# Waits in POOL's scatters, on the masks of the second order and the columns of the first sort

## The chip, the cores and the metric

The kernel runs on one core of a Trainium2 chip. The metric is the time of one execution on the device, in microseconds (us). TensorE (PE), VectorE (DVE), ScalarE (ACT), POOL (GpSimd) and SP (SyncE) run side by side and meet through semaphores: an instruction raises one when it is done, and an engine waits until one has reached a number.

## The reference, cut to what matters

A graph layer with 6250 nodes of 256 features and 106250 edges (50000 random pairs in both directions, and a loop at each node). The layer normalizes the nodes, adds a two-step hypergraph convolution and a linear attention, and then a mixture of eight experts. What the change touches is ahead of the convolution, whose sums run over the edges:

```python
def _hconv(x, W, b, src, dst, n):
    xt = x @ W
    ...
    m = jax.ops.segment_sum(xt[src], dst, num_segments=n) * Binv[:, None]
    out = jax.ops.segment_sum(m[dst], src, num_segments=n) * Dinv[:, None]
    return out + b
```

Two convolutions, each with two such sums, make four passes over all edges. A pass gathers one row for each edge and adds it to the sum of the edge's target. For that the edges are needed in two orders: sorted by `dst` (order 0, for passes 0 and 2) and by `src` (order 1, for passes 1 and 3).

## The kernel before

**Names.** Nodes are cut into NB = 49 blocks of P = 128. The edges lie in SBUF as EC = 832 columns of 128. A sorted order has up to NC = 832 chunks of 128 edges; U = 16 columns make a turn.

**Counting an order.** For order `o`, VectorE's `histogram(o)` writes one mask for each block (L881: which edges belong to block b) into a ring of MR = 4, and TensorE multiplies each into the counts (L1446); VectorE waits for TensorE before it overwrites a mask, two masks to a release. `carries(o)` turns the counts into starting places, with one exchange with TensorE. `positions(o)` then writes the 49 masks again; TensorE ranks the edges within each block (L1465, L1466) and VectorE puts the ranks into `pos` (L920). Each mask raises `s_mask` by one, so this counter goes to 4 x 49: order 0's histogram and positions, then order 1's. In `positions(1)` TensorE also transposes a block of normalized nodes (L1494) and multiplies it with the first weights (L1501); ScalarE copies both (L681, L683), TensorE waits for the copy before it goes to the next block, and SP stores the results.

**The first sort.** With places known, order 0 is sorted in two ways at once. The first 384 columns (SC_FROM = 24 turns) go through DRAM: POOL's `scatter(i, h)` issues one indirect DMA for each column (L603), which writes 128 words of four bytes to their places in `scattered_d`. The two semaphores `s_sc[h]` take turns every 16 columns, and a batch waits until the batch two before it has landed. The other 448 columns are sorted by products: VectorE makes two one-hot tiles for each column (L1018, L1019), ScalarE scales one (L688, L689) and raises `s_ohs[0]`, and TensorE adds four products (L1516). VectorE may be 16 columns ahead and gets a release from TensorE every four.

**The order of the work.** VectorE's program is `keys(0)`, `histogram(0)`, `carries(0)`, `positions(0)`, the places of the first 384 columns (which let the scatters start), the statistics of the normalization, then `keys(1)`, `histogram(1)`, `carries(1)`, `positions(1)`, fields and chunk numbers, the 448 columns, and `unpack(0)`, which joins the two parts. `unpack(0)` waits for TensorE's sums and for SP's read-back of `scattered_d` (L433, L434), which waits for all scatters. Behind its scatters POOL waits for several things, clears the first accumulator (L620, a memset) and runs `gather_pass(0)`, which starts when `unpack(0)` is done.

**The passes.** `gather_pass(p)` issues one indirect DMA for each of 831 chunks (L595) into a ring; once the ring is full it waits before each gather for VectorE's sum of an earlier chunk (L1095, counted in `s_acc`). TensorE multiplies a chunk with its one-hot tile (L1595). Pass 0 also carries the columns of the second sort. After pass 3 come the dense second weights, the normalization and the experts.

Of the kernel before, what the change touches and what calls it, by code (L numbers as in the profile page):

```python
# [48 lines left out]
def gps_layer(nc, x, src, dst, gnn_w1, gnn_b1, gnn_w2, gnn_b2, gnn_a, wqkv, wout, bout,  # L49
# [9 lines left out]
    NB = -(-N // P)  # L59
# [69 lines left out]
    with ctx:  # L129
# [3 lines left out]
        def sem(name):  # L133
            return ctx.enter_context(nc.semaphore(name))
# [96 lines left out]
        def column(o, f, c):  # L231
# [78 lines left out]
        s_mask, s_hist, s_nch, s_first, s_carry, s_rank, s_put = [  # L310
            sem(n) for n in ("s_mask", "s_hist", "s_nch", "s_first", "s_carry", "s_rank", "s_put")]
        s_oh, s_ohs = [[sem(f"{n}{o}") for o in range(2)] for n in ("s_oh", "s_ohs")]
# [29 lines left out]
        s_yl = [sem(f"s_yl{k}") for k in range(2)]  # L342
        sort_from = (SC_FROM, 0)
        N_CONST = 15
        XG0 = 4 * (NAG // AS) * AG * 16
        N_VEC = 4 * 16
        N_FW = 8 * 16
# [43 lines left out]
        def _(sp):  # L391
# [131 lines left out]
            for k in range(ER):  # L523
                sp.wait_ge(s_g[k], XG0 + 16 * (NCE // ER + 1))
            sp.wait_ge(s_ge, NCE + 1)
# [11 lines left out]
        def _(pool):  # L537
# [58 lines left out]
                                          bass.IndirectOffsetOnAxis(idx[p % 2][:, c:c + 1], 0)).then_inc(s_g[c // AG % AS], 16)  # L596


            def scatter(i, h):
                if i:  # L600
                    pool.wait_ge(s_sc[h], i * (U * 16))
                for c in range((2 * i + h) * U, (2 * i + h + 1) * U):
                    gp.indirect_dma_start(scattered_d, bass.IndirectOffsetOnAxis(ln["place"][:, c:c + 1], 0),  # L603
                                          ln["edge"][:, c:c + 1], None).then_inc(s_sc[h], 16)

# [4 lines left out]
            for i in range(SC_TURNS):  # L610
                for h in range(2):
                    scatter(i, h)
# [241 lines left out]
        def _(dve):  # L854
# [124 lines left out]
            dve.wait_ge(s_edges, 64)  # L979
            dve.wait_ge(s_const, N_CONST)  # L980

# [452 lines left out]
        def _(pe):  # L1434
            MM, TR = nc.tensor.matmul, nc.tensor.transpose
            pe.wait_ge(s_const, N_CONST)

# [330 lines left out]
            def turn_x(k, count):  # L1768
                pe.wait_ge(s_g[k % ER], XG0 + count)
                for kt in range(KT):  # L1770
                    m = TR(PS[:, k % 2, kt * P:(kt + 1) * P], fe["xg"][:, k % ER, kt * P:(kt + 1) * P], ident[:, :])
                m.then_inc(s_t1e, 1)
# [53 lines left out]
```

## Time and profile before

| | us |
|---|---|
| median of 3 runs | 7225.45 |
| lowest and highest run | 7224.84, 7228.71 |
| the profiled execution, device time | 7247.44 |
| its span, first to last instruction | 7245.7 |
| POOL busy, share of the span | 3836.9 (53%) |
| of it the 3324 gathers (L595) | 3203.2 |
| of it the 384 scatters (L603) | 383.0 |

The profile is of one execution. Its page gives the busy time of each engine and the waits before instructions; "remote" and "another core or an unknown queue" mean that the profile has no instruction that ended the wait, and "issue" that the engine waited for nothing that the profile shows. The gathers fill the time from 1102.8 us to about 6420 us. The scatters lie between 140.4 and 651.3 us.

### The profile page before, as it was taken

To read this page: it belongs to the slowest core of one execution; us is meant where nothing else is said; L and a number is where in the kernel's file an instruction comes from. 1 tells how busy PE (TensorE), PEld (TensorE's weight loads), DVE (VectorE), ACT (ScalarE), POOL (GpSimd) and SP (SyncE) were. 2 spreads that over 40 slices of the span, in tenths; PEclk is the share of its full clock that TensorE was granted. 3 is DMA by queue.
4 is the path that set the end of the run, shared out by engine and by line. 5 is a ranking of instruction groups with operands and counts; after the bars stand their busy time and mean duration, and the time that the engine had idled before them with its cause. 6 is when DMAs were issued, how large, how long until landed. Compare 5 with 4: busy or idle time off the path is not lost.

```text
span 7245.7 us, 69161 instructions
## 1 busy us (share of the span) xinstructions
PE 4230.0 (58%) x16858; PEld 2805.5 (39%) x16859; DVE 3550.3 (49%) x11329; ACT 1263.8 (17%) x3299; POOL 3836.9 (53%) x3969
## 2 busy tenths in 40 slices
PE   3113896888888646665653544444344544455995
PEld 1002553555555434443432433333233333344663
DVE  6002775666666545554545444444444443357233
ACT  0001783444444200000001000000000000002332
POOL 3774004666666356666653666666456666620442
PEclk8556998999999878888877777777667766676997
DMA  3002101222222323333322344443423233332114
GB/s 99 1 6 66 39 1 58 86 86 86 87 87 87 95 76 95 93 94 90 95 82 91 115 119 119 118 119 115 132 76 90 87 90 89 90 109 72 60 63 142
DMA packets 322697, 616.76 MB, mean 85 GB/s; under 512 B 79717, under 2 KB 199097, under 8 KB 321849
## 3 DMA queue, kind: packets, MB, share of 16 engines
q0 software_dynamic: 182400, 464.97, 22.1%
q1 hardware_dynamic: 127932, 133.60, 5.6%
q10 hardware_dynamic: 12028, 14.28, 0.6%
q8 instruction: 141, 2.31, 0.1%
q14 instruction: 196, 1.60, 0.1%
HBM read 525.55 MB, written 87.01 MB: 85 GB/s over the span
## 4 chain that ended last, share of the span: by engine, by line
PE 34%; another core or an unknown queue 25%; DVE 22%; issue 14%; DVEq 2%; DMA 1%; POOL 1%; ACT 1%; SPq 0%; ACTq 0%; PEldq 0%; PEld 0%; POOLq 0%
PE PS L1595 14%; DVE rowset L1095 12%; PE PS L1516 9%; PE PS L1777 3%; PE PS L1801 3%; DVE ohg L1104 2%; PE PS L1633 2%; DVE region L1019 1%; DVE ohg L1099 1%; DVEq L1086 1%; PE PS L1794 1%; DVE region L920 1%; DMA rowset<-ye_d 1%; PE PS L1671 1%
## 5 line engine op out<-in xcount | busy, mean ns | idle before, releaser
L595 POOL DMA_INDIRECT rowset<-table,idx x3324 | 3203.2, 964 | 2114.3 <-DVE rowset L1095 1044.9
L1595 PE MATMUL PS<-rowset,ohg 128*128 x7040 | 2200.6, 460 | 2195.3 <-DVE rowset L1095 1398.9
L1095 DVE TENSOR_TENSOR rowset<-rowset,PS 128x257 f32 (+1 forms) x3520 | 1478.4, 420 | 2505.4 <-remote 1580.1
L1595 PEld LDWEIGHTS PS<-rowset,ohg 128*128 128x128 f32 x7040 | 1539.0, 230 | 2819.2 <-issue 2572.5
L1104 DVE TENSOR_SCALAR ohg<-iota,dl 128x128 f32<-128x128 f16 x2640 | 780.7, 296 | 87.3 <-issue 87.2
L1516 PE MATMUL PS<-region 128*128 128x416 f16 x3328 | 697.6, 355 | 0.0
L688 ACT ACTIVATE region<-region 128x128 f16<-128x128 f16 x832 | 334.1, 402 | 739.8 <-DVE region L1019 502.1
L603 POOL DMA_INDIRECT scattered_d<-rowset x384 | 383.0, 997 | 139.5 <-issue 127.9
L1516 PEld LDWEIGHTS PS<-region 128*128 128x128 f16 x3328 | 338.5, 102 | 287.3 <-issue 47.1
L1018 DVE TENSOR_SCALAR region<-iota_c,region 128x832 f16<-128x832 f16 x832 | 380.9, 458 | 22.7 <-issue 22.4
L1516 PE MATMUL PS<-rowset,region 128*128 128x416 f16 x1792 | 320.3, 340 | 9.1 <-ACT region L689 9.1
L689 ACT ACTIVATE region<-region 128x128 f16<-128x128 f16 x832 | 320.9, 386 | 0.0
L717 ACT ACTIVATE rowset<-z 128x1799 f32<-128x1799 f16 x21 | 34.3, 1687 | 1317.1 <-DVE rowset L1095 1317.1
L1018 DVE TENSOR_SCALAR rowset<-iota_c,region 128x832 f16<-128x832 f16 x448 | 203.5, 454 | 74.9 <-PE PS L1516 74.6
L1516 PEld LDWEIGHTS PS<-rowset,region 128*128 128x128 f16 x1792 | 174.6, 97 | 155.1 <-ACT region L689 10.0
L1446 PE MATMUL PS<-rowset 128*128 128x416 f16 x196 | 59.2, 458 | 293.5 <-issue 190.1
L729 ACT ACTIVATE region<-PS 128x1024 f32<-128x1024 f32 x49 | 50.1, 1023 | 964.1 <-PEq L1440 714.2
L920 DVE COPY_PREDICATED region<-rowset,PS 128x832 f32<-128x832 uint16 x98 | 107.4, 1096 | 225.4 <-remote 204.4
L1019 DVE TENSOR_SCALAR region<-iota_h,region 128x128 f16<-128x128 f16 x832 | 215.2, 259 | 0.0
L651 POOL DMA_INDIRECT ye_d<-rowset,fs x108 | 106.3, 984 | 197.9 <-DVE fs L1394 140.7
L1777 PE MATMUL PS<-region,ohg 128*128 x436 | 206.9, 597 | 0.0
L1801 PE MATMUL PS<-rowset 128*128 x864 | 204.1, 379 | 0.0
(322 smaller groups left out, 3575.7 us busy)
## 6 DMA issues: line engine op xcount, KB each, us to landing
rowset<-table,idx POOLq DMA_INDIRECT x3324
table<-rowset SPq DMA_DIRECT2D x21, 896.0 KB, 5.3
region<-xt_d SPq DMA_DIRECT2D x98, 128.0 KB
rowset<-ye_d SPq DMA_DIRECT2D x12, 1024.0 KB, 7.4
xpad_d<-rowset SPq DMA_DIRECT2D x1, 6272.0 KB, 20.7
xn_d<-rowset SPq DMA_DIRECT2D x49, 128.0 KB
xt_d<-rowset SPq DMA_DIRECT2D x49, 128.0 KB
table<-rowset SPq DMA_DIRECT2D x49, 128.0 KB
```

Source lines behind the costliest of these rows:

```text
L595: gp.indirect_dma_start(rowset[:, at + c % ring, 0:F], None, tables[p], bass.IndirectOffsetOnAxis(idx[p % 2][:, c:c + 1], 0)).then_inc(s_g ...
L603: gp.indirect_dma_start(scattered_d, bass.IndirectOffsetOnAxis(ln["place"][:, c:c + 1], 0), ln["edge"][:, c:c + 1], None).then_inc(s_sc[h] ...
L688: A(ohv[:, k % RING, 0, :], ohs[o][:, k % RING, :], ACT.Copy, scale=column(o, 2, c))
L689: A(ohv[:, k % RING, 1, :], ohs[o][:, k % RING, :], ACT.Copy, scale=column(o, 3, c)).then_inc(s_ohs[o], 1)
L1018: TS(ohc[o][:, k % RING, :], iota_c[:, 0:NC], column(o, 0, c), None, ALU.is_equal)
L1019: TS(ohs[o][:, k % RING, :], iota_h[:, :], column(o, 1, c), None, ALU.is_equal).then_inc(s_oh[o], 1)
L1095: TT(a, a, chunk_sum(p, k), ALU.add).then_inc(s_acc[p], 1)
L1104: m = TS(ohg[:, k % U, :], iota_1[:, :], dl[p % 2][:, i * U + k:i * U + k + 1], None, ALU.is_equal)
L1516: m = MM(PS[:, 2 * f + h, 0:HC], ohv[:, k % RING, f, :], ohc[o][:, k % RING, h * HC:(h + 1) * HC], start=False, stop=False)
L1595: m = MM(chunk_sum(p, k), ohg[:, k, :], rowset[:, ds(slot_of[k], 1), 0:width(p)].rearrange("p a f -> p (a f)"), start=True, stop=True)
L1777: m = MM(PS[:, 2 + k % 2, :], xT[:, k % 2, kt * P:(kt + 1) * P], fr["w1"][:, ds(e, 1), kt, :].rearrange("p a f -> p (a f)"), start=kt == 0 ...
L1801: m = MM(PS[:, 6 + k % 2, 0:F], fe["hT"][:, k % 2, t * P:(t + 1) * P], fa_["w2"][:, ds(es[k], 1), t, :].rearrange("p a f -> p (a f)"), sta ...
```

## The change

`scatter` calls a new function, `let_pass(c)`, before each of its indirect DMAs. For columns 32 to 55 it waits on `s_mask` for the masks of the second order's histogram, two more with each column. For columns 56 to 125 it waits for the masks of the second order's positions, seven more with ten columns. For columns 126 to 139, as for 0 to 31, it waits for nothing. From column 140 on it waits on `s_ohs[0]` for the columns of the first sort by products, eight more with five scatters. Nothing else is changed.

```diff
--- before.py
+++ after.py
@@ -342,6 +342,7 @@
         s_yl = [sem(f"s_yl{k}") for k in range(2)]
         sort_from = (SC_FROM, 0)
         N_CONST = 15
+        MASKS_FROM, MASKS_TO, RANKS_TO, COLUMNS_FROM = 32, 56, 126, 140
         XG0 = 4 * (NAG // AS) * AG * 16
         N_VEC = 4 * 16
         N_FW = 8 * 16
@@ -596,10 +597,20 @@
                                           bass.IndirectOffsetOnAxis(idx[p % 2][:, c:c + 1], 0)).then_inc(s_g[c // AG % AS], 16)
 
 
+            def let_pass(c):
+
+                if MASKS_FROM <= c < MASKS_TO:
+                    pool.wait_ge(s_mask, 2 * NB + 2 * (c - MASKS_FROM) + 1)
+                elif MASKS_TO <= c < RANKS_TO:
+                    pool.wait_ge(s_mask, 3 * NB + (c - MASKS_TO) * 7 // 10)
+                elif COLUMNS_FROM <= c:
+                    pool.wait_ge(s_ohs[0], (c - COLUMNS_FROM) * 8 // 5 + 1)
+
             def scatter(i, h):
                 if i:
                     pool.wait_ge(s_sc[h], i * (U * 16))
                 for c in range((2 * i + h) * U, (2 * i + h + 1) * U):
+                    let_pass(c)
                     gp.indirect_dma_start(scattered_d, bass.IndirectOffsetOnAxis(ln["place"][:, c:c + 1], 0),
                                           ln["edge"][:, c:c + 1], None).then_inc(s_sc[h], 16)
```

## Rows read from the trace of the kernel before

**Rows 1.** The page's first line.

```profile
span 7245.7 us, 69161 instructions
```

**Rows 2.** Stretches: PE, PEld, DVE, ACT, POOL busy (xcount), PEclk, DMA share, GB/s.

```profile
206.00:430.00 224.00, 32.94 (x84) 8.40 (x82) 14.30 (x39) 0.00 (x0) 168.22 (x175) 0.50 0.02 0
...
461.00:677.00 216.00, 34.33 (x92) 19.60 (x92) 12.17 (x19) 8.61 (x22) 140.93 (x137) 0.55 0.06 14
677.00:750.00 73.00, 71.83 (x390) 55.16 (x391) 53.48 (x78) 45.15 (x119) 0.00 (x0) 0.96 0.64 212
...
767.00:1095.00 328.00, 318.89 (x1783) 173.66 (x1782) 246.57 (x896) 272.99 (x896) 8.94 (x1) 0.98 0.01 2
```

**Rows 3.** The chain in order of time, 100 to 1300 us: start, length, what.

```profile
192.72 280.99 another core or an unknown queue
...
658.30 19.13 another core or an unknown queue
...
777.12 308.91 PE PS L1516 x1728
...
1098.20 1.02 DVE region L1031
```

**Rows 4.** The scatters' line: duration in ns, first and last start.

```profile
L603 POOL DMA_INDIRECT scattered_d<-rowset x384: 954/958/1912, 140.4 to 650.3; - x192
```

**Rows 5.** Waits from 150 to 660 us: total, times, longest.

```profile
ACT rowset L683 <- remote: 296.3, 2, 281.0
```

**Rows 6.** VectorE in order of time: start, length, what, idle before.

```profile
28.36 1.23 DVE L881 TENSOR_SCALAR rowset<-region 128x832 f16<-128x832 f16 x4
...
48.96 1.02 DVE L891 TENSOR_TENSOR_SCAN region<-PS,iota_c 128x416 f32<-128x416 f32 x1 [0.69 <-PE PS L1446]
...
57.60 0.94 DVE L881 TENSOR_SCALAR rowset<-region 128x832 f16<-128x832 f16 x3
...
195.83 1.33 DVE L881 TENSOR_SCALAR rowset<-region 128x832 f16<-128x832 f16 x4 [1.50 <-DVE region L877]
...
216.13 0.83 DVE L881 TENSOR_SCALAR rowset<-region 128x832 f16<-128x832 f16 x2 [10.53 <-remote]
227.33 0.66 DVE L881 TENSOR_SCALAR rowset<-region 128x832 f16<-128x832 f16 x2 [10.37 <-remote]
...
445.03 1.02 DVE L891 TENSOR_TENSOR_SCAN region<-PS,iota_c 128x416 f32<-128x416 f32 x1 [16.42 <-remote]
...
460.85 1.14 DVE L881 TENSOR_SCALAR rowset<-region 128x832 f16<-128x832 f16 x3
...
751.55 0.59 DVE L969 CAST region<-region 128x832 int32<-128x832 f32 x1
...
766.57 9.61 DVE L1018 TENSOR_SCALAR rowset<-iota_c,region 128x832 f16<-128x832 f16 x1 [0.25 <-PEq L1510]
```

**Rows 7.** TensorE in order of time, second histogram.

```profile
208.45 0.87 PE L1446 MATMUL PS<-rowset 128*128 128x416 f16 x2 [0.53 <-remote]
216.57 1.57 PE L1446 MATMUL PS<-rowset 128*128 128x416 f16 x4 [7.24 <-issue]
```

**Rows 8.** POOL in order of time: two stretches of scatters, then a gather.

```profile
181.02 0.95 POOL L603 DMA_INDIRECT scattered_d<-rowset  x1 [0.30 <-issue]
...
606.91 1.21 POOL L603 DMA_INDIRECT scattered_d<-rowset  x1 [0.89 <-issue]
...
634.92 1.20 POOL L603 DMA_INDIRECT scattered_d<-rowset  x1 [0.90 <-issue]
...
1405.13 0.95 POOL L595 DMA_INDIRECT rowset<-table,idx  x1 [0.31 <-issue]
```

**Rows 9.** POOL's lines from 1250 to 2400 us.

```profile
L595 POOL DMA_INDIRECT rowset<-table,idx x749 | 761.6, 1017 | 387.9 <-issue 195.1 <-DVE rowset L1095 170.5 <-SPq L447 22.3
```

**Rows 10.** Gathers alone, a stretch of the third pass: POOL busy (xcount), PEclk, DMA.

```profile
4400.00:4550.00 150.00, 98.14 (x105) 0.74 0.40 117
```

**Rows 11.** Waits from 1250 to 2400 us.

```profile
DVE rowset L1095 <- remote: 201.5, 65, 5.8
```

## The prediction

> **What bounds the kernel now.** I read the slices of the page first, then the stretches from 140 to 1100 us, then the chain, then POOL, VectorE and TensorE in order of time, and last the gather passes as a second sight of the same thing. The execution is one long line of stages [rows 1]; the change touches the second of them, between the first order's positions and the first gather.
>
> In that stage VectorE, ScalarE and TensorE are nearly idle while POOL is busy: from 206 to 430 us VectorE works 14.3 of 224 us, from 461 to 677 us 12.2 of 216, and TensorE's granted clock is 0.50 (1.2 GHz) in the first of these [rows 2]. Right after the last scatter the same stages run at full speed [rows 2]: from 677 to 750 us 78 VectorE instructions, which are 39 masks and 39 puts, so 1.87 us for one block's pair; from 767 to 1095 us the columns. The chain says the same: 281 us from 192.7 us on belong to no engine, and the last such piece ends at 677.4 us, although the last scatter was issued at 650.3 [rows 3, 4]. ScalarE waits 296.3 us for something that the profile can't name [rows 5].
>
> What is late? The mask at 227.33 us waits for the products of the four masks before it in the ring, the last of which began at 208.45 us and took 0.87 us: 18.0 us from TensorE to VectorE. In the other direction nothing is late: the mask that began at 216.13 us is followed by its product at 216.57 [rows 6, 7]. So what TensorE releases comes late while POOL scatters back to back.
>
> Why? POOL starts a scatter every 1.26 us (0.958 us, then 0.30 us), yet the stretch from 606.91 to 634.92 us holds 20 of them, 1.40 us each, with POOL itself held at its ends [rows 4, 8]. From the first scatter at 140.4 us to the clearing at 677.4 us it is 537 us for 384, again 1.40 us. My reading, an inference: something behind POOL passes one indirect DMA per 1.40 us; POOL overfills it by 0.14 us with each, and TensorE's releases stand behind what is piled up.
>
> The gathers tell what pacing does. There POOL waits for VectorE's sums before each gather once the ring is full. 749 gathers take 1150 us, 1.535 us each, in the first pass, and 105 take 150 us, 1.43 us each, in a later one, so near the 1.40 [rows 9, 10], and the unnamed wait of VectorE's sums that remains is 201.5 us in 1150, at most 5.8 us at a time [rows 11].
>
> **The change part by part.** Nothing is removed; POOL gets a wait ahead of 24, 70 and 244 of the 384 scatters. The last of these 338 waits is satisfied at column 389 of 448, and no mask and no column waits for a scatter, so nothing can lock.
>
> The waits themselves: a gather that waits for a sum already done starts 1.25 us after the one before (0.95 us plus 0.31 us idle) [rows 8], no longer than without one: nothing each, on a queue that isn't the bound. Bound: one gap more, 0.30 us x 338 = 101 us, hidden wherever 1.40 us is the pace. I take nothing.
>
> Queued behind the waiting instruction are the later scatters, the memset of the first accumulator and the gathers; SP's read-back of the scattered edges waits for all of them, and VectorE's unpacking for that. A late scatter therefore costs only if the last one lands later than column 448.
>
> The first 32 scatters are free and run as before; number 32 was issued at 181.02 us, and the first second-order mask begins at 195.83 [rows 6, 8]. So the first wait binds, POOL stands still, and the pile (32 x 0.14 = 4.5 us) is gone before the masks start. From 195.8 us to the unpacking at 1098.2 us [rows 3] it is 902.4 us now. Term by term, before and after:
>
> Histogram: 195.8 to 445.0 is 249.2 us now. With POOL quiet the first order needed 28.4 to 49.0, 20.6 us [rows 6]. A scatter passes per two masks, 24 in all; at the paced 1.50 us (between 1.43 and 1.535) this is 36 us. Lower bound 20.6; upper 24 x 2.80 = 67 (each waits behind two).
>
> Carries: 445.0 to 460.9, 15.9 us now; 49.0 to 57.6, 8.6 us, when quiet [rows 6]. Two hops from TensorE at one service of 1.40 us: 11.4 us.
>
> Positions: 460.9 to 751.5, 290.6 us now. Quiet, a block takes 1.87 us. Each lets 1.43 scatters go (70 for 49), 2.0 us of service, and its TensorE to ScalarE hop may stand behind one of them: between half a service and a whole, 1.05 us, so 2.92 us x 49 = 143 us. Lower bound 70 x 1.40 = 98; upper (1.87 + 2.80) x 49 = 229.
>
> Fields and chunk numbers: 751.5 to 766.6, 15.1 us, unchanged; the 14 scatters without a wait run here.
>
> Columns: 766.6 to 1098.2, 331.6 us now, of which 9.5 us is VectorE's first column held under POOL's memset (9.61 us in place of 0.43) [rows 2, 6]. Undisturbed a column takes 0.715 us (1728 products in 308.9 us, four a column [rows 3]). Now 1.6 columns pass per scatter, 1.14 us, less than 1.40, so scatters set the pace: 243 steps x 1.50 = 364.5 us, then 59 columns x 0.715 = 42.2 us, 1 us to the unpacking, and the memset somewhere in the last columns, half of its 9.5 hidden by the 16 columns ahead: 412.7 us. Lower bound 243 x 1.40 = 340 for the first part. This stage gets 81 us longer: that is where part of the gain goes back, and the columns are what is late next.
>
> Sum after: 36 + 11.4 + 143 + 15.1 + 412.7 = 618.2 us against 902.4: 284 us less. The gather passes start earlier and are otherwise as before. The profiled execution took 7247.4 us, 22 us above the median of the three runs; the gain lies in none of what separates them, so 7225.4 - 284 = 6941 us.
>
> A mechanism that speaks against this: scatters now run under VectorE's columns, where VectorE is busy 246.6 of 328 us [rows 2]. If descriptors could only be written while VectorE rests, a scatter's 0.96 us would need 3.87 us. The gathers of the first pass, under the same column instructions, took 1017 ns on average against 958 for a scatter by itself [rows 4, 9]: 6% more, not four times. The Trainium skill's page "SBUF — State Buffer", section "SBUF: two separate sides", says that VectorE in its two-port modes locks GpSimd out of the shared ports, so that it can't write descriptors. By that rule the columns would stretch by the factor just given; the memset that held a VectorE column for 9 us agrees that there is a lock, the gathers don't agree that descriptors suffer much from it.
>
> **The rivals.** *Never empty* (0.20): every stage hides behind the service. 352 scatters x 1.40 = 493 us from 195.8, then 42.2 + 1 + 5: unpacking at 737, 361 us less, 6864 us. For it: a later pass keeps 1.43 us. Against: each block of the positions has a hop that nothing overlaps.
>
> *Pacing leaves the hops long* (0.14): POOL falls behind in the columns, since its thresholds come every 1.14 us and it needs 1.26, so it runs free again and piles up. With hops of 18.0 us and 16 columns ahead, a column takes 1.125 us: 438 + 48 = 486 us; with the upper bounds of the others (67 + 16 + 229 + 15) 813 us, 89 less, 7136 us. TensorE's clock falling to 1.2 GHz in the gaps belongs here.
>
> *Slower, by the columns alone* (0.04): TensorE's release comes once per 28.0 us, as in the late cycle [rows 8], for 16 columns: 1.75 us x 389 = 681, + 48; with the forecast's other terms (205.5) 934.5 us, 32 us more, 7257 us. It decides from 1.67 us a column on. Against: a POOL that must wait for columns empties the pile.
>
> *Slower, by the lock* (0.02): 243 x 3.87 = 940, + 48 + 205.5: 291 us more, 7517 us. Against it stand the 1017 ns.
>
> *No change* (0.03): the gain is eaten exactly. That the wait has no effect is excluded, as number 32 comes 15 us before its mask.
>
> **How the numbers follow.** The forecast has the remaining 0.57; its own range, from the bounds of positions (45 us down, 86 up) and of the paced columns (24 down), is 6872 to 7027 us. About 0.2% (14 us) either way is what a measurement can tell from no change. Faster: 0.57 + 0.20 + 0.14 = 0.91; same 0.03; slower 0.04 + 0.02 = 0.06. The range goes down to 6860, just below *never empty*, and up to 7085, through half of the long hops; it leaves out the rest of those, the slower ones and no change, 0.17 in all.
>
> **What would show it.** The second histogram ends by about 235 us and the positions by about 390; the scatters spread to about 770 us in place of 650, some 1.5 us apart where columns run, mean length about 1.0 us; the piece of the chain that belongs to no engine shrinks from 281 us to a few us at a time; unpacking at about 815 us; gather passes of the same length. Wrong if a block of the positions stays above 4 us or a column above 1.2 us (long hops), or if scatters themselves grow beyond 1.5 us (the lock).

## The result, and the profile after

The changed kernel takes 6929.85 us (median of 8 runs, 6921.39 to 6943.59) where the kernel before took 7225.59 us (8 runs beside it, 7218.88 to 7228.71). The ratio is 0.9594, interval 0.9583 to 0.9604: 296 us less, against the 284 us forecast. The profiled execution took 6933.84 us. The diff moves the gathers' line by 1 and the later ones by 11: gathers are L596, scatters L614, masks L892, puts L931, the columns' one-hots L1029 and L1030, ScalarE's scaling L699 and L700, the sort's products L1527.

The stretches of the second order's histogram, its positions and the columns that run beside scatters (PE, PEld, DVE, ACT, POOL busy (xcount), PEclk, DMA share, GB/s) stand against [rows 2]:

```profile
187.60:222.90 35.30, 24.79 (x98) 9.16 (x98) 16.87 (x50) 0.00 (x0) 24.73 (x25) 0.80 0.03 4
231.50:351.00 119.50, 99.49 (x486) 71.92 (x486) 67.34 (x99) 54.48 (x143) 73.30 (x76) 0.91 0.49 157
366.40:735.00 368.60, 314.51 (x1519) 155.15 (x1518) 225.55 (x773) 231.29 (x771) 233.75 (x239) 0.89 0.02 1
```

TensorE's granted clock was 0.50 in [rows 2]'s first stretch, where TensorE worked 32.9 of 224 us; in these three it is 0.80 to 0.91. The histogram had 249.2 us and has 35.3.

VectorE in order of time, to be held against [rows 6] (first mask of the second order, the scan behind the last, a column under POOL's memset, the unpacking):

```profile
187.58 1.23 DVE L892 TENSOR_SCALAR rowset<-region 128x832 f16<-128x832 f16 x4
...
222.86 1.02 DVE L902 TENSOR_TENSOR_SCAN region<-PS,iota_c 128x416 f32<-128x416 f32 x1 [1.07 <-PE PS L1457]
...
743.97 10.23 DVE L1029 TENSOR_SCALAR rowset<-iota_c,region 128x832 f16<-128x832 f16 x1 [5.31 <-remote]
...
797.26 1.02 DVE L1042 CAST region<-PS 128x832 f16<-128x832 f32 x1 [10.02 <-PEq L1451]
```

The scatters' line (durations in ns, first and last start, and what ended POOL's idle time before them) stands against [rows 4]:

```profile
L614 POOL DMA_INDIRECT scattered_d<-rowset x384: 952/958/1356, 140.4 to 741.2; - x192
...
  issue: 97.6, 303
  ACT region L700: 85.5, 58
  DVE rowset L892: 42.2, 22
```

The 384 scatters now take until 741 us and not 650, and POOL waits for masks 22 times and for columns 58 times. They don't cost more by the piece. In the chain (start, length, what), the piece of 281 us of [rows 3] is gone, and unnamed pieces before the unpacking are a few us long, as these:

```profile
171.44 8.41 another core or an unknown queue
...
241.76 3.80 another core or an unknown queue
...
721.50 5.16 another core or an unknown queue
```

The first gather is issued at 801.9 us and the last at 6098.5, where it was 1102.8 and 6419.4: 301 us lie ahead of the passes, 20 us in them, and the rest after them is 7 us longer. That adds up to the 314 us between the two profiled executions, 18 us more than between the medians. The 20 us can't be put down to the change: with free gathers the passes took 5284 us (first to last gather) in the run with nine columns to five scatters and 5313 us in the one with a large memset (both below).

### The profile page after: what moved, and what is told of

Same layout as the page of the kernel before. It is cut to its first block, busy times and chain, and to the rows that moved or that the text cites. A ratio compares the mean times of both kernels' runs of the same rounds, so it can differ in the third digit from the quotient of the medians.

```text
span 6932.1 us, 69182 instructions
## 1 busy us (share of the span) xinstructions
PE 4262.0 (61%) x16858; PEld 2818.5 (41%) x16859; DVE 3570.7 (52%) x11329; ACT 1259.6 (18%) x3299; POOL 3831.7 (55%) x3969
## 4 chain that ended last, share of the span: by engine, by line
PE 36%; DVE 24%; another core or an unknown queue 21%; issue 14%; DVEq 2%; DMA 1%; ACT 1%; POOL 1%; ACTq 0%; SPq 0%; PEldq 0%; PEld 0%; POOLq 0%
PE PS L1606 14%; DVE rowset L1106 12%; PE PS L1527 9%; PE PS L1788 3%; PE PS L1812 3%; DVE ohg L1115 2%; PE PS L1644 2%; DVE region L1030 1%; DVE ohg L1110 1%; DVEq L1097 1%; PE PS L1805 1%; DMA rowset<-ye_d 1%; DVE region L931 1%; PE PS L1457 1%
## 5 line engine op out<-in xcount | busy, mean ns | idle before, releaser
L596 POOL DMA_INDIRECT rowset<-table,idx x3324 | 3204.5, 964 | 2093.1 <-DVE rowset L1106 1034.4
L1527 PE MATMUL PS<-region 128*128 128x416 f16 x3328 | 695.5, 355 | 0.0
L614 POOL DMA_INDIRECT scattered_d<-rowset x384 | 376.5, 980 | 236.7 <-issue 97.6
L699 ACT ACTIVATE region<-region 128x128 f16<-128x128 f16 x832 | 334.0, 401 | 740.6 <-DVE region L1030 514.1
L1527 PEld LDWEIGHTS PS<-region 128*128 128x128 f16 x3328 | 338.4, 102 | 287.6 <-issue 47.1
L1527 PE MATMUL PS<-rowset,region 128*128 128x416 f16 x1792 | 366.1, 363 | 62.6 <-issue 54.4
L1029 DVE TENSOR_SCALAR region<-iota_c,region 128x832 f16<-128x832 f16 x832 | 379.5, 456 | 23.9 <-issue 23.9
L700 ACT ACTIVATE region<-region 128x128 f16<-128x128 f16 x832 | 321.0, 386 | 0.0
L1029 DVE TENSOR_SCALAR rowset<-iota_c,region 128x832 f16<-128x832 f16 x448 | 229.3, 512 | 152.9 <-remote 118.6
L1527 PEld LDWEIGHTS PS<-rowset,region 128*128 128x128 f16 x1792 | 182.5, 103 | 246.4 <-issue 114.6
L1030 DVE TENSOR_SCALAR region<-iota_h,region 128x128 f16<-128x128 f16 x832 | 216.8, 261 | 0.0
L699 ACT ACTIVATE region<-rowset,region 128x128 f16<-128x128 f16 x448 | 174.6, 390 | 158.1 <-DVE rowset L1030 135.5
L1812 PEld LDWEIGHTS PS<-rowset 128*128 128x128 f32 x864 | 164.2, 190 | 68.4 <-issue 51.7
```

The costliest lines, as they stand in the source:

```text
L596: gp.indirect_dma_start(rowset[:, at + c % ring, 0:F], None, tables[p], bass.IndirectOffsetOnAxis(idx[p % 2][:, c:c + 1], 0)).then_inc(s_g ...
L699: A(ohv[:, k % RING, 0, :], ohs[o][:, k % RING, :], ACT.Copy, scale=column(o, 2, c))
L700: A(ohv[:, k % RING, 1, :], ohs[o][:, k % RING, :], ACT.Copy, scale=column(o, 3, c)).then_inc(s_ohs[o], 1)
L1029: TS(ohc[o][:, k % RING, :], iota_c[:, 0:NC], column(o, 0, c), None, ALU.is_equal)
L1030: TS(ohs[o][:, k % RING, :], iota_h[:, :], column(o, 1, c), None, ALU.is_equal).then_inc(s_oh[o], 1)
L1527: m = MM(PS[:, 2 * f + h, 0:HC], ohv[:, k % RING, f, :], ohc[o][:, k % RING, h * HC:(h + 1) * HC], start=False, stop=False)
```

## The experiments

The first four ran on a chip on which the kernel before took 7308.14 us, the others beside 7220 to 7235 us. So they are compared by the ratio to the kernel before, run on the same chip; the changed kernel's is 0.9594.

### The change in two halves

*Masks alone*: the changed kernel without

```diff
-                elif COLUMNS_FROM <= c:
-                    pool.wait_ge(s_ohs[0], (c - COLUMNS_FROM) * 8 // 5 + 1)
```

> The changed kernel without the waits from column 140 on: the first 126 scatters are paced by the masks, the other 258 run free. Theory (a service passes one indirect DMA per 1.40 us, POOL overfills it at 1.26 us, and TensorE's releases stand behind the pile): the columns start at about 366 us as in the changed kernel, the scatters are through by about 711 us (258 x 1.40), and until then VectorE gets its release for 16 columns only every 20 to 28 us; 200 to 275 columns by then, the rest at 0.715 us: unpacking at 836 to 890 us, 6970 to 7025 us in all. Rival (16 columns of slack cover the late releases, the waits in the columns are worth nothing): columns at 0.8 us, unpacking at 725 to 770 us, 6860 to 6900 us, faster than the changed kernel's 6930.

*Columns alone*: without

```diff
-                if MASKS_FROM <= c < MASKS_TO:
-                    pool.wait_ge(s_mask, 2 * NB + 2 * (c - MASKS_FROM) + 1)
-                elif MASKS_TO <= c < RANKS_TO:
-                    pool.wait_ge(s_mask, 3 * NB + (c - MASKS_TO) * 7 // 10)
-                elif COLUMNS_FROM <= c:
+                if COLUMNS_FROM <= c:
```

> The changed kernel without the waits of columns 32 to 125: the first 140 scatters run free as before the change, the other 244 wait for the columns. Theory of the service: the second histogram crawls at 5.6 us a mask until the free scatters are through at about 335 us, then histogram, carries and positions go at full speed, columns from about 466 us, unpacking at about 897 us, 7030 us in all. Rival (what counts is only that scatters no longer run ahead of the columns; the masks' waits just move scatters about): within 20 us of the changed kernel's 6930.

Masks alone took 7206.80 us, ratio 0.9863 (0.9845 to 0.9881); columns alone 7114.47 us, 0.9730 (0.9705 to 0.9754). The second met what was expected, in its places too (unpacking at 897.25 us). The first missed it: it gave 101 us, about half of that, with 36 columns (144 products) by 702 us where 200 to 275 were expected, and the unpacking at 1002.69 us. The two gains, 0.0137 and 0.0270 of the time before, add up to the whole change's 0.0406.

Why masks alone gave little is the most telling stretch of the study. Its last put comes at 354 us, about as early as in the changed kernel; then the first sort starts at 380 us under scatters that nothing slows. All engines in order of time there (POOL's scatters, and PEld and PE, weight loads and products of the sort):

```profile
482.13 0.96 POOL L612 DMA_INDIRECT scattered_d<-rowset  x1 [0.30 <-issue]
482.57 0.51 PE L1525 MATMUL PS<-rowset,region 128*128 128x416 f16 x1 [3.69 <-issue]
483.39 0.96 POOL L612 DMA_INDIRECT scattered_d<-rowset  x1 [0.30 <-issue]
483.97 0.10 PEld L1525 LDWEIGHTS PS<-rowset,region 128*128 128x128 f16 x1 [3.40 <-issue]
484.66 0.96 POOL L612 DMA_INDIRECT scattered_d<-rowset  x1 [0.30 <-issue]
485.37 0.51 PE L1525 MATMUL PS<-rowset,region 128*128 128x416 f16 x1 [2.29 <-issue]
485.92 0.96 POOL L612 DMA_INDIRECT scattered_d<-rowset  x1 [0.31 <-issue]
486.77 0.10 PEld L1525 LDWEIGHTS PS<-rowset,region 128*128 128x128 f16 x1 [2.70 <-issue]
```

TensorE's instructions start 1.40 us apart, weight load and product in turn, none of them waiting for data. VectorE shows the same a little earlier, while it still had columns to make:

```profile
384.55 0.26 DVE L1028 TENSOR_SCALAR rowset<-iota_h,region 128x128 f16<-128x128 f16 x1 [0.96 <-issue]
385.95 0.44 DVE L1027 TENSOR_SCALAR rowset<-iota_c,region 128x832 f16<-128x832 f16 x1 [1.14 <-issue]
387.35 0.26 DVE L1028 TENSOR_SCALAR rowset<-iota_h,region 128x128 f16<-128x128 f16 x1 [0.96 <-issue]
```

L1027 raises no semaphore and L1028 does; both take 1.40 us. So it isn't a release alone that is late: each instruction of the held engine takes a turn of 1.40 us (not to be mixed up with the kernel's turns of 16 columns). Four columns (the distance of two releases) are 16 loads and 16 products, 32 x 1.40 = 44.8 us; the stretch from 478.0 to 522.8 us holds exactly that, and VectorE gets on after its long waits at 476.98, 521.78, 566.58, 611.38 and 656.18 us, 44.8 us apart each time. The kernel before fits too: a pair of masks there is 4 loads and 4 products, 8 x 1.40 = 11.2 us, the distance of the masks at 216.13 and 227.33 in [rows 6]; and in its positions two puts come 28.00 us apart (602.00 and 630.00), where TensorE has 10 loads and 10 products for a block. The turn doesn't always show in the starts, though: the four products of a pair run in one burst of 1.57 us (216.57 in [rows 7]), and only VectorE's next pair comes 11.2 us later. So an engine may run some instructions ahead of their turns; where between its start and its release an instruction waits for its turn is not shown. The two windows (columns as above; masks alone, then the kernel before):

```profile
478.00:522.80 44.80, 8.09 (x16) 1.66 (x16) 2.65 (x9) 2.49 (x9) 33.83 (x37) 0.50 0.02 1
```

```profile
216.50:227.70 11.20, 1.57 (x4) 0.39 (x4) 0.83 (x4) 0.00 (x0) 8.46 (x10) 0.50 0.02 0
```

### Is it the pile of scatters, or their size?

*At most two scatters in flight*, in the kernel before, each with a semaphore of its own and no wait on another engine (`FLY` is 2; the final waits count alike):

```diff
-                if i:
-                    pool.wait_ge(s_sc[h], i * (U * 16))
...
+                    if c >= FLY:
+                        pool.wait_ge(s_sc[c % FLY], c // FLY * 16)
```

> The kernel before the change, with no wait on another engine, but a scatter waits until the scatter two before it has landed, each of the two in flight with its own semaphore. Theory of the service: at most two scatters stand ahead of a release, hops of at most 2.8 us; histogram about 42 us, positions at most 206 us, columns from about 461 us at 0.8 us each, scatters one per 1.40 to 1.6 us and through by about 715 us: unpacking at about 820 us, 6950 us in all, so the pacing need not come from the engines that profit. Rival (the gain needs POOL to stand still when an engine is behind): hops stay at 10 us and more, 7150 us or more.

*Half of each scatter*, in the kernel before: only the first 64 of the 128 words (`HALF`), so the kernel leaves half of the scattered edges out.

```diff
-                    gp.indirect_dma_start(scattered_d, bass.IndirectOffsetOnAxis(ln["place"][:, c:c + 1], 0),
-                                          ln["edge"][:, c:c + 1], None).then_inc(s_sc[h], 16)
+                    gp.indirect_dma_start(scattered_d, bass.IndirectOffsetOnAxis(ln["place"][0:HALF, c:c + 1], 0),
+                                          ln["edge"][0:HALF, c:c + 1], None).then_inc(s_sc[h], 16)
```

> The kernel before the change, without any of the new waits, but each scatter writes only the first 64 of its column's 128 edges, so half of the scattered edges are left out of the result. Theory, if the service goes by words or descriptors: a scatter needs 0.70 us of it, less than POOL's spacing, nothing piles up, and all stages run at full speed though POOL scatters back to back: unpacking at about 665 us, 6790 us in all. If the service goes by DMAs (16 completions each): as before, about 7225 us. Rival (it is POOL's activity itself that holds the engines): as before too, with the hops in the second histogram still near 18 us.

Neither changed anything: 7312.29 us, 1.0003 (0.9991 to 1.0015), and 7308.26 us, 1.0004 (0.9992 to 1.0016). With two in flight the masks are still 11.2 us apart, though POOL waits for a landing only 2.4 us in all:

```profile
219.03 0.66 DVE L882 TENSOR_SCALAR rowset<-region 128x832 f16<-128x832 f16 x2 [9.84 <-remote]
230.22 0.66 DVE L882 TENSOR_SCALAR rowset<-region 128x832 f16<-128x832 f16 x2 [10.54 <-issue]
241.43 0.83 DVE L882 TENSOR_SCALAR rowset<-region 128x832 f16<-128x832 f16 x2 [10.54 <-remote]
```

So scatters land about as fast as they are issued, and a pile of them that the releases stand behind, as the prediction had it, doesn't exist. Nor is 1.40 us the rate at which scatters pass: with two in flight 197 of them start from 190 to 440 us, 1.27 us each. The first and the last 50 us of that stretch (POOL's scatters, busy and xcount, PEclk, DMA share, GB/s):

```profile
190.00:240.00 50.00, 38.11 (x40) 0.50 0.02 0
...
390.00:440.00 50.00, 37.14 (x39) 0.50 0.02 0
```

With half the words POOL starts one every 1.20 us where nothing holds it, and later is itself held to 1.40 us each, as it is for a time with all of them (466.68 less 461.07 is 4 x 1.40); why POOL is held there stays open:

```profile
461.07 1.10 POOL L603 DMA_INDIRECT scattered_d<-rowset  x1 [0.30 <-issue]
...
466.68 1.23 POOL L603 DMA_INDIRECT scattered_d<-rowset  x1 [0.30 <-issue]
```

The 1.40 us doesn't go by the words of a scatter.

### Turns by the instruction

*Products in halves*, in the kernel before: the second order's histogram makes each product of 416 columns as two of 208.

```diff
+                    parts = 1 + o
+                    w = HE // parts
                     for h in range(2):
-                        m = MM(PS[:, h, 0:HE], spread[:, NB - 1 - b:NB - 1 - b + P], ln["mask"][:, b % MR, h * HE:(h + 1) * HE],
-                               start=b == 0, stop=b == NB - 1)
+                        for n in range(parts):
+                            m = MM(PS[:, h, n * w:(n + 1) * w], spread[:, NB - 1 - b:NB - 1 - b + P],
+                                   ln["mask"][:, b % MR, h * HE + n * w:h * HE + (n + 1) * w], ...)
```

> The kernel before, with each product of the second order's histogram made in two halves of 208 columns: 8 matmuls and 8 weight loads for a pair of masks and not 4 and 4, with the same releases and the same work in total. Theory (TensorE gets one instruction through in 1.40 us while POOL scatters): a pair of masks takes 16 x 1.40 = 22.4 us and not 11.2 us, the histogram is not done when the scatters end at 651 us, and with the rest after it the time is 20 to 45 us longer (1.003 to 1.006). Rival (a release takes a fixed 9 to 10 us to cross, however many instructions stand before it): a pair stays at 11 to 12 us and the time within 0.2%.

It took 7265.02 us, 1.0056 (1.0037 to 1.0074), 38 us more, as the theory had it. The window of one pair of masks, with twice the instructions and the same 1.57 us of products as before:

```profile
237.10:259.50 22.40, 1.57 (x8) 1.05 (x8) 0.70 (x4) 0.00 (x0) 16.91 (x19) 0.50 0.02 0
```

16 instructions, 22.40 us. A hop of fixed length would have stayed at 11.2.

### Pace without a wait

*A memset ahead of each scatter*, in the kernel before, from column 32 on, of 128x16 (small) or 128x200 (large). POOL waits for its own last memset and for no other engine.

```diff
+                    if c >= 2 * U:
+                        if c > 2 * U:
+                            pool.wait_ge(s_fill, c - 2 * U)
+                        gp.memset(fs[:, 600:800], 0.0).then_inc(s_fill, 1)
                     gp.indirect_dma_start(scattered_d, ...
```

> The kernel before, with a memset of 128x16 by POOL ahead of each scatter from column 32 on, and no wait on another engine. In the kernel before a scatter follows the next after 1.26 us; a memset of this size took 0.13 us there, so the spacing becomes some 1.40 to 1.55 us. Theory, as the trace of the run with masks alone suggests it (there TensorE's weight loads and matmuls stand exactly 1.40 us apart while POOL scatters at 1.26 us): while scatters follow each other faster than one in 1.40 us, each other engine gets one instruction through in 1.40 us; at a slower pace they run freely. Then the pace alone brings what the change brought, 0.950 to 0.970 of the time before. Rival: the gain comes from POOL standing still until VectorE has finished a step, and a pace that knows nothing of VectorE brings little: 0.990 to 1.003. Should the spacing come out below 1.40 us, the theory expects no change either.

> The same with a memset of 128x200, by the rows of other memsets some 0.2 to 0.6 us, so a spacing of 1.55 to 1.95 us. Theory: the other engines run freely from the first mask of the second order on (a pair of masks in under 2 us and not 11.2 us), and the scatters, 352 of them at this spacing, end at 730 to 870 us; the time is 0.955 to 0.980 of that before, by the later of the scatters' and the columns' ends. Rival (only waits on VectorE help): a pair of masks still takes about 11 us and the time is not below 0.99.

The small one took 7197.44 us, 0.9958 (0.9942 to 0.9975); the large one 6863.22 us, 0.9498 (0.9475 to 0.9521), faster than the changed kernel and than what was expected (0.955 to 0.980). The small memset fits into the 0.30 us that POOL spends between two scatters, so their least spacing stays 1.27 us. The engines were not held as hard as before, though (a pair of masks took 5.8 us on average from 218 to 299 us), so the theory's plain "no change" was too simple for it. POOL in order of time with the large one:

```profile
252.38 0.96 POOL L608 DMA_INDIRECT scattered_d<-rowset  x1 [0.17 <-POOL fs L607]
253.34 0.28 POOL L607 MEMSET fs<- 128x200 f32 x1
253.79 0.97 POOL L608 DMA_INDIRECT scattered_d<-rowset  x1 [0.17 <-issue]
254.76 0.28 POOL L607 MEMSET fs<- 128x200 f32 x1
255.20 1.20 POOL L608 DMA_INDIRECT scattered_d<-rowset  x1 [0.17 <-issue]
```

The least spacing is 1.40 us; 173 scatters went in the 260 us from 400 to 660, 1.50 us each on average and not the 1.55 to 1.95 expected. A pair of masks took 2.1 to 3.6 us from 201 to 218 us, where under 2 us were expected. The sort's products in this run (durations in ns, first and last start) and VectorE's unpacking:

```profile
L1521 PE MATMUL PS<-rowset,region x1792: 336/339/551, 377.5 to 705.9; 128*128 128x416 f16 x200
```

```profile
707.11 1.02 DVE L1036 CAST region<-PS 128x832 f16<-128x832 f32 x1 [8.33 <-PEq L1445]
```

All 448 columns pass in 328 us, 0.73 us each beside scatters, where the changed kernel took 431 us. The rival, that POOL must stand still until VectorE has finished a step, falls: pace alone brings more than the waits.

### The ratio of columns to scatters

*Nine columns to five scatters*, in the changed kernel:

```diff
-                    pool.wait_ge(s_ohs[0], (c - COLUMNS_FROM) * 8 // 5 + 1)
+                    pool.wait_ge(s_ohs[0], (c - COLUMNS_FROM) * 9 // 5 + 1)
```

> The changed kernel with nine columns of the first sort to five scatters instead of eight, so that the 244 paced scatters use up 438 of the 448 columns and not 389. Theory: the stage lasts as long as its 244 scatters at the 1.54 us measured in the changed kernel, 376 us, and what columns are left over then (some 10 instead of 59, at 0.72 us each); a spacing above 1.40 us is kept if nine columns to five scatters take 9 x 0.72 / 5 = 1.30 us at the least, so POOL again waits for its own work in part and the spacing falls towards 1.40 to 1.50 us. 25 to 60 us less than the changed kernel: 0.950 to 0.956 of the kernel before. Rival: at this ratio the waits let scatters through in bunches closer than 1.40 us, the other engines are held again, and the stage is no shorter: 0.958 to 0.975.

It took 6893.79 us, 0.9545 (0.9527 to 0.9563), the time expected. The spacing did not fall, as was thought it might: the last scatter comes at 748.0 us, 7 us later than in the changed kernel, 1.57 us each. But the unpacking comes at 766.31 us and not at 797.26:

```profile
766.31 1.02 DVE L1042 CAST region<-PS 128x832 f16<-128x832 f32 x1 [4.54 <-PEq L1451]
```

The scatters set the length of the columns' stage, and columns left over behind them are lost time.

### The same pace in the passes

*The memset ahead of each scatter and of each of the 3324 gathers*, as `fill()`, of four sizes: 128x200, 128x140, 128x320, 128x220.

```diff
+            def fill():
+                if filled:
+                    pool.wait_ge(s_fill, len(filled))
+                filled.append(gp.memset(fs[:, 600:800], 0.0).then_inc(s_fill, 1))
...
+                    fill()
                     gp.indirect_dma_start(rowset[:, at + c % ring, 0:F], None, tables[p],
```

> The run with a memset of 128x200 ahead of each scatter, and the same memset ahead of each of the 3324 gathers of the four passes. In the passes of the changed kernel the gathers are 1.57 us apart on average but 1.26 us where POOL catches up. Theory: in those stretches TensorE and VectorE are held to one instruction in 1.40 us as in the sort, and a pace above 1.40 us frees them; how much of the passes that is, the traces so far do not say. If it is a large part, the passes get 100 to 300 us shorter: 0.905 to 0.937 of the kernel before. Rival: a pass is bound by the exchange between TensorE, VectorE and ScalarE and by POOL's own rate where it is not held by them; then the memset of 0.28 to 0.7 us costs some of it: 0.948 to 0.985.

> The run with a memset of 128x200 ahead of each scatter and gather, with a memset of 128x140. Two memsets were measured beside scatters: 128x16 in 0.12 us, 128x200 in 0.28 us; between them 128x140 takes 0.23 us, and a scatter follows the next after 0.95 + 0.23 + 0.17 = 1.35 us where nothing holds POOL, below 1.40 us. Theory (the bound lies at one indirect DMA in 1.40 us): TensorE falls behind in the second histogram and in the columns as in the kernel before, the chain there shows pieces of 5 to 20 us or longer, and the time is 0.955 to 0.995. Rival (any memset beside the DMAs helps in proportion to its length): 0.930 to 0.950.

> The same with 128x320: 0.12 + (304/184) x 0.16 = 0.38 us, so a DMA every 1.50 us at the least. Theory: 1.40 us is passed already with 128x200, and what is longer only adds to POOL's own time: where the other engines are freed fully at 1.40 us, 3676 x 0.10 = 370 us at most, of which POOL has hidden waits for about half: 0.925 to 0.965. Rival: at 1.40 us, right on the bound, the other engines still fall behind at times (a pass has waits of TensorE's of up to 27 us), and 1.50 us frees them further: 0.895 to 0.914.

> The run with a memset of 128x200 ahead of each scatter and gather, with 128x220: 0.017 us more each, so a DMA every 1.41 us at the least and not every 1.395 us. Theory (a sharp bound at 1.40 us, which 128x200 just misses): what TensorE and VectorE still fall behind in the passes goes away, and the time is 0.895 to 0.913 of that before. Rival: with 128x200 the bound is met, as memsets and DMAs now and then take longer than their least, and the longer memset costs up to 3676 x 0.017 = 63 us: 0.915 to 0.925.

| memset | least spacing, us | first gather at, us | first to last gather, us | time, us | ratio (interval) |
|---|---|---|---|---|---|
| none (kernel before) | 1.26 | 1102.8 | 5316.6 | 7220 to 7235 | 1 |
| 128x140 | 1.36 | 1062.7 | 5194.0 | 7089.43 | 0.9819 (0.9791 to 0.9846) |
| 128x200 | 1.40 | 724.1 | 5062.1 | 6613.95 | 0.9157 (0.9142 to 0.9172) |
| 128x220 | 1.41 | 741.4 | 5045.6 | 6608.79 | 0.9140 (0.9122 to 0.9159) |
| 128x320 | 1.50 | 758.3 | 5208.3 | 6763.95 | 0.9369 (0.9353 to 0.9385) |

Ahead of the passes there is a step of 339 us between 1.36 and 1.40 us of least spacing. POOL in order of time at 128x140, whose scatters average 1.39 us from 400 to 660 us (187 in 260), so that the edge lies between 1.39 and 1.50 us on average:

```profile
300.76 0.96 POOL L614 DMA_INDIRECT scattered_d<-rowset  x1 [0.17 <-issue]
301.72 0.23 POOL L593 MEMSET fs<- 128x140 f32 x1
302.12 0.96 POOL L614 DMA_INDIRECT scattered_d<-rowset  x1 [0.17 <-issue]
```

In the passes the curve is smooth. The gathers' group, with 128x200 and then with 128x320 (busy, mean ns | idle before them, what ended it):

```profile
L604 POOL DMA_INDIRECT rowset<-table,idx x3324 | 3250.6, 978 | 590.1 <-issue 486.7 <-POOL fs L593 98.8 <-DVE rowset L1106 4.6
L593 POOL MEMSET fs<- 128x200 f32 x3676 | 1083.5, 295 | 268.3 <-issue 208.5 <-DVE rowset L1106 51.6 <-remote 3.1
```

```profile
L604 POOL DMA_INDIRECT rowset<-table,idx x3324 | 3196.0, 961 | 584.0 <-POOL fs L593 488.3 <-issue 85.9 <-DVE rowset L1106 9.8
L593 POOL MEMSET fs<- 128x320 f32 x3676 | 1488.2, 405 | 113.2 <-issue 111.1 <-remote 0.6
```

At 1.50 us POOL waits for VectorE only 9.8 us in all and is itself the bound: 3324 x 1.50 = 4986 of the 5208 us. At 1.40 us VectorE and TensorE get on fast enough, and the passes are 251 us shorter than with free gathers on the same pace of scatters (first to last gather 5313.0 us there). So the theory met the time of the first three runs; 128x220 against 128x200 is undecided, as 0.914 lies between what the two readings expected. These are the fastest versions, 0.914 and 0.916 against 0.959 for the change.

## Why the prediction was right, and where not

**The places.** Right: with POOL's pace cut, the second histogram, the positions and the first sort run, and the columns give part of the gain back. Term by term, in us:

| | before | forecast | after |
|---|---|---|---|
| histogram | 249.2 | 36 | 35.3 |
| carries | 15.9 | 11.4 | 8.6 |
| positions | 290.6 | 143 | 119.5 |
| fields, chunk numbers | 15.1 | 15.1 | 15.4 |
| columns | 331.6 | 412.7 | 430.9 |
| sum | 902.4 | 618.2 | 609.7 |

The sum is 8.5 us lower than forecast, and the first mask comes 8.3 us earlier (187.58 in place of 195.83 in [rows 6]), which no term had: POOL stands still from scatter 32 on, and the steps of VectorE ahead of the masks were held by scatters as well (five in a row start 1.40 to 1.75 us apart from 182.00 to 188.13 us; after the change the last three of the same five come 0.70 us apart). Together the unpacking starts 300.9 us earlier; the prediction said 284. The sum is closer than its parts: positions 23.5 us too long and columns 18.2 us too short cancel for the most part, which is luck.

**Carries and positions** were sized too long. Both had a charge for a service that a hop may stand behind, and carries took 8.6 us, which is the quiet time of the first order to a tenth. A block of the positions took 2.44 us, 0.57 us more than the quiet 1.87 and not 1.05.

**Columns** were sized too short by 18 us. The 243 paced steps took 374.8 us, 1.54 us each and not 1.50 (10 us); the memset held one column for its full 10.23 us, where half was taken as hidden (5 us); some 3 us are spread. The likely reason for the 1.54 is in the waits: POOL waited for ScalarE before 58 scatters only and sent others in bunches at 1.26 us, in which the engines are held; VectorE waited 113.3 us unnamed in that stage. At an even pace of 1.50 us a scatter the columns took 0.73 us each.

**The mechanism** was half right. The number 1.40 us, and that scatters closer together than that do the harm, were read correctly, and the step between 1.36 and 1.40 us bears it out. The step that failed is that something passes one scatter per 1.40 us and TensorE's releases stand behind what is piled up. Neither a limit of two in flight nor half the words moved the time, and scatters passed at 1.27 us. What is held is every instruction of an engine, with a semaphore or without: 8, 16 and 32 instructions of TensorE took 11.2, 22.4 and 44.8 us. The 18.0 us that the prediction called a hop, and the 28.0 us of its rival, were the queue of TensorE's own instructions.

Two of the readings behind that step were wrong. The 537 us for 384 scatters are no rate of theirs: the last one started at 650.3 us, 1.33 us each on average, and the 27 us up to 677.4 are the last of TensorE's held blocks. And VectorE's side is late too where it has several masks to hand over: the four masks written from 195.83 to 197.16 us were taken up by products at 196.64, 197.95, 199.35 and 200.75 us.

The term of the histogram wasn't harmed (36 us forecast, 35.3 measured), since both readings end the stall at the same pace; the expectation for masks alone was, which took the columns as less held than they are.

**The rivals.** *Never empty* would have needed the scatters to pass at 1.40 us throughout; they averaged 1.54 in the columns. What the range leaves out adds up to 0.16 and not 0.17. *Long hops* and *slower by the columns* are excluded by 2.44 us a block and by 1.54 us for 1.6 columns. *Slower by the lock*: the 244 scatters under VectorE's columns took 958 ns in the median and 981 on average; before the change all 384 took 958 and 997. The Trainium skill's page "SBUF — State Buffer", section "SBUF: two separate sides", has VectorE's two-port modes lock GpSimd out; the trace agrees the other way round, with VectorE's 10.23 us under POOL's memset, and shows no cost on the scatters.

**Open.** What makes the turn of 1.40 us is not shown: it isn't the words of a DMA, nor a pile of scatters that haven't landed. Nor is a pure law of the DMA rate enough, since the small memset left the spacing at 1.27 us and halved what a pair of masks took.

## What to carry to other kernels

When several engines crawl while POOL issues indirect DMAs back to back, divide the length of a stalled step by the number of instructions in it: a constant quotient (1.40 us here) suggests that the DMAs' rate holds them, and not a dependence. Then pace the DMAs at that quotient or just above; 0.28 us put between them was worth 5% in the sort and another 3% in the gathers. Here a pace tied to another engine's progress came in bunches and kept part of the loss, and a pace of POOL's own brought more.

## What the runs showed of the hardware

- With an indirect DMA every 1.26 us from POOL, TensorE got one instruction through per 1.40 us, weight loads counted singly (32 in 44.8 us, four times over from 476.98 us on, with masks alone). VectorE's starts were 1.40 us apart there from 384.55 us on.
- A scatter of 64 words kept POOL busy 0.89 us and one of 128 words 0.96 us; POOL started either kind every 1.40 us for a time, and the whole kernel took the same time with both (ratio 1.0004).
- Gathers were affected as scatters were: the four passes got 4.7% shorter (5313.0 to 5062.1 us) by a memset of 0.28 us ahead of each.
